# Projecting the first group's keys ahead of its queries, and copying the first two groups' position rows without DRAM

## The diff under test

In the first opening step the keys of group 0 are projected before the tokens are turned and the queries projected. For this the weight of the keys and the context are split earlier on VectorE and ScalarE, and all that follows for group 0 is done in the order keys, queries (the counts of the semaphores with it: nth_part). For groups 0 and 1 SyncE copies the position rows straight from posp into the stacks, in three copies for each side and half in place of one load from pos_scr; the position rows of these groups are no longer stored to DRAM, and those of groups 2 to 7 are stored as before. The count that a stack's semaphore is to reach changes accordingly (stack_dmas). The diff:

```diff
--- before.py
+++ after.py
@@ -65,6 +65,7 @@
 LAG = 2
 UP_TMP, DOWN_TMP = 4, 2
 STACK_DMAS = 8
+FIRST_STACK_DMAS = STACK_DMAS + 2 * (PARTS - 1)
 
 
 FACTOR_AT = [HC * (2 ** (k + 1) - 2) for k in range(BLOCK_STAGES)]
@@ -457,6 +458,10 @@
             last_group = Group(G - 1, G - 1, 0)
             eng.wait_ge(bank_free[1][c], use(1, "output", last_group) + 1)
 
+        def nth_part(g, n):
+
+            return 4 * g.n + ((n + 2) % 4 if g.start == 0 else n) + 1
+
         flat = "p a b -> p (a b)"
         made_pieces = [(blocks[1][1 - last_block].rearrange(flat), None)]
         made_pieces += [tuple(w[:, c:c + HC // 2, :].rearrange(flat) for w in (w2h, w2l)) for c in (0, HC // 2)]
@@ -477,6 +482,10 @@
         def bank_is_full(eng, s, name, g, c):
 
             eng.wait_ge(bank_full[s][c], use(s, name, g) + 1)
+
+        def stack_dmas(stacks):
+
+            return FIRST_STACK_DMAS + STACK_DMAS * (stacks - 1) if stacks > 0 else 0
 
         def round_of(g):
 
@@ -512,7 +521,7 @@
                 def store_parts(g, pieces):
 
                     for n in pieces:
-                        wait_apart(sp, parts_done, 4 * g.n + n + 1)
+                        wait_apart(sp, parts_done, nth_part(g, n))
                         side, m = n // 2, n % 2
                         sp.dma_start(part_scr[g.start % 2, side, m].rearrange("a p n -> p a n"),
                                      parts[:, n]).then_inc(parts_stored[n], 16)
@@ -527,7 +536,7 @@
                             sp.wait_ge(pos_split, 1)
                             load_ones(1)
                         if g.start == 2:
-                            sp.wait_ge(pos_stored, 64)
+                            sp.wait_ge(pos_stored, 32)
                     for side in range(2):
                         wait_apart(sp, parts_stored[2 * side + half], 16 * (g.n + 1))
                     if attend is not None:
@@ -545,11 +554,16 @@
                     if g.start == 0 and half == 0:
 
                         sp.wait_ge(pos_split, 1)
-                        store_positions(0, 2)
-                        sp.wait_ge(pos_stored, 32)
                     for side, st, _ in sides:
                         to = st[:, half].rearrange("p h n -> p (h n)")
                         row = 6 * HD + (PARTS if side == 0 else 0)
+                        if g.start < 2:
+
+                            rows = HEADS * g.n + HH * half
+                            for a in range(PARTS):
+                                sp.dma_start(st[row + a:row + a + 1, half], posp[rows:rows + HH, side, a, :])\
+                                    .then_inc(stack_in[r][half], 16)
+                            continue
                         sp.dma_start(to[row:row + PARTS],
                                      pos_scr[side, :, bass.ds(g.n, 1), half * HH:(half + 1) * HH].rearrange("a g h n -> a (g h n)"))\
                             .then_inc(stack_in[r][half], 16)
@@ -570,7 +584,7 @@
                             sp.wait_ge(parts_stored[c], 16 * G)
                         sp.dma_start(wet[:], w_exp_t).then_inc(wet_in, 16)
                     if value:
-                        store_parts(value, (2, 3))
+                        store_parts(value, (2, 3) if value.start else (0, 1))
                     if maxima and attend:
                         move_max(maxima, 0)
                     if value:
@@ -580,7 +594,10 @@
                     if maxima and attend:
                         move_max(maxima, 1)
                     if maxima and maxima.start == 1:
-                        sp.wait_ge(pos_stored, 64)
+                        sp.wait_ge(pos_stored, 32)
+                        for r in range(2):
+                            for half in range(2):
+                                sp.wait_ge(stack_in[r][half], 16 * stack_dmas(1))
                         sp.dma_start(down_x[:], w_con).then_inc(wc_in, 16)
                     if butterfly == "up blocks":
                         sp.wait_ge(grow, BLOCK_STAGES - 1)
@@ -599,8 +616,8 @@
                     if g:
 
                         for half in range(2):
-                            wait_apart(sp, stack_in[g.start % 2][half], 16 * STACK_DMAS * round_of(g))
-                        store_parts(g, (0, 1))
+                            wait_apart(sp, stack_in[g.start % 2][half], 16 * stack_dmas(round_of(g)))
+                        store_parts(g, (0, 1) if g.start else (2, 3))
                     if maxima and maxima.start == 0:
                         sp.wait_ge(masked_ready, 1)
 
@@ -626,7 +643,7 @@
                 pipeline(sp, step)
                 for r in range(2):
                     for half in range(2):
-                        sp.wait_ge(stack_in[r][half], 16 * STACK_DMAS * G // 2)
+                        sp.wait_ge(stack_in[r][half], 16 * stack_dmas(G // 2))
                 for n in range(GB):
                     sp.wait_ge(max_in[n], 32 * G)
                 with sp.Fori(0, G) as g:
@@ -648,7 +665,7 @@
                 def third_parts(g, pieces):
 
                     for n in pieces:
-                        wait_apart(pool, part2_done, 4 * g.n + n + 1)
+                        wait_apart(pool, part2_done, nth_part(g, n))
                         nc.gpsimd.tensor_tensor(part(n, 2), rest[:, n % 2], part(n, 1), ALU.subtract)\
                             .then_inc(parts_done, 1)
 
@@ -683,7 +700,7 @@
                 def step(butterfly, maxima, attend, project, value):
                     keys_ahead = value and not attend
                     if keys_ahead:
-                        third_parts(value, (2, 3))
+                        third_parts(value, (2, 3) if maxima else (0, 1))
                     if project and not value:
                         norm_rstd(pool, project.n)
                         pool.wait_ge(xn_done, 1)
@@ -709,7 +726,7 @@
                             .then_inc(ctx_split[0], 1)
                         if project.start == 0:
                             norm_rstd(pool, 1)
-                        third_parts(project, (0, 1))
+                        third_parts(project, (0, 1) if project.start else (2, 3))
                         if project.start == 1:
                             nc.gpsimd.memset(values[1][:], 1.0).then_inc(ones_ready, 1)
 
@@ -761,6 +778,12 @@
 
                     act.wait_ge(pair_full[c], at(pair_table, "attn", g) + 1)
                     nc.scalar.activation(attn_parts(butterfly)[0][:, c, :], PAIR_BANK[c], ACT.Copy).then_inc(a_high, 1)
+
+                def take_ctx(g):
+
+                    act.wait_ge(ctx_in, 16 * (g.n + 1))
+                    for c in range(2):
+                        nc.scalar.activation(ch[:, c], ctx_raw[:, c], ACT.Copy).then_inc(ctx_high, 1)
 
                 def take_values(g, c):
                     bank_is_full(act, 1, "value", g, c)
@@ -837,9 +860,9 @@
                             attn_high("up mixes", before(attend), 1)
                         if attend and i >= 2 and i % 2 == 0:
                             take_heads(attend, i // 2 - 1)
-                        if value and i < 2:
+                        if value and value.start and i < 2:
                             first_part(value, 2 + i)
-                        if value and 2 <= i < 4:
+                        if value and value.start and 2 <= i < 4:
                             second_part(value, i)
                         if maxima and i in (4, 6):
                             take_rows(maxima, i // 2 - 2)
@@ -850,6 +873,8 @@
                             take_product(PRODUCT_TURNS.index(i))
                     if attend:
                         take_heads(attend, GB - 1)
+                    if project and project.start == 0:
+                        take_ctx(project)
                     if project:
                         for c in range(2):
                             bank_is_full(act, 0, "turn_x", project, c)
@@ -872,13 +897,15 @@
                     if attend:
                         for c in range(1 if butterfly == "up mixes" else 2):
                             attn_high(butterfly, attend, c)
-                    if project:
-
-                        act.wait_ge(ctx_in, 16 * (project.n + 1))
-                        for c in range(2):
-                            nc.scalar.activation(ch[:, c], ctx_raw[:, c], ACT.Copy).then_inc(ctx_high, 1)
-                        if project.start == 0:
-                            take_weights((2, 3))
+                    if project and project.start:
+                        take_ctx(project)
+                    if project and project.start == 0:
+                        for n in (2, 3):
+                            first_part(project, n)
+                        take_weights((2,))
+                        for n in (2, 3):
+                            second_part(project, n)
+                        take_weights((3,))
                     if butterfly == "up blocks":
                         take_blocks(1)
```

(29 more changed lines are left out.)

## The program it belongs to

```python
def attention(query, keys, values, query_pos, key_pos, mask):
    Q, K, V = query @ W_q.T, keys @ W_k.T, values @ W_v.T         # each split in 16 heads
    scores = einsum(Q, K) / sqrt(16) - slope * (query_pos - key_pos)
    scores = where(mask == 0, -inf, scores)
    e = exp(scores - max(scores))
    return (e / (1 + sum(e))) @ V, then @ W_o.T

x = x + attention(layernorm(x), ctx, ctx, ...)
h = gelu(butterfly(layernorm(x) @ W_exp + b_exp) + up_bias)
x = x + butterfly(h) @ W_con + b_con + down_bias
```

## The kernel as it stood

| | before |
|---|---|
| time, median of 3 runs | 492.18 us (491.37 to 492.66) |
| time of the profiled execution | 492.46 us |
| its span | 490.7 us |
| mean granted TensorE clock | 0.988 |

### Profiler output for the unedited kernel

One profiled execution on the slowest core, in us unless ns is written; L12 is line 12 of the kernel. 1 busy time (PEld: TensorE's weight loads), 2 busy tenths in 40 slices (PEclk: granted clock), 3 DMA queues, 4 the chain that ended last, 5 costly groups with the idle time before them and its releaser, 6 DMA issues.

```text
span 490.7 us, 11099 instructions
## 1 busy us (share of the span) xinstructions
PE 455.4 (93%) x4244; PEld 379.4 (77%) x4244; DVE 317.1 (65%) x648; ACT 279.8 (57%) x533; POOL 185.2 (38%) x323
## 2 busy tenths in 40 slices
PE   7693999999999999998978989999999999999995
PEld 3552766878878787886856768989898989898994
DVE  4886678786887968769497676454545453535342
ACT  3451276587776877666478875444535353545441
POOL 3526135277675867744058512030303030303010
PEclk9989799999999999999999999999999999999999
DMA  8988897989769495878920000010101010100101
GB/s 278 300 246 195 257 257 247 262 253 218 204 191 237 144 231 150 206 182 292 240 51 7 2 1 1 1 44 1 43 1 44 0 44 0 44 13 31 41 5 45
DMA packets 28935, 61.48 MB, mean 125 GB/s; under 512 B 5091, under 2 KB 22243, under 8 KB 25315
## 3 DMA queue, kind: packets, MB, share of 16 engines
q1 hardware_dynamic: 28722, 60.74, 44.7%
q10 hardware_dynamic: 162, 0.04, 0.1%
HBM read 42.80 MB, written 17.56 MB: 123 GB/s over the span
## 4 chain that ended last, share of the span: by engine, by line
PE 70%; DMA 9%; DVE 8%; POOL 4%; SPq 4%; ACT 2%; issue 2%; DVEq 0%; POOLq 0%
PE psum L1455 19%; PE psum L1436 18%; PE psum L1243 14%; PE psum L1184 6%; PE psum L1199 4%; SPq L543 2%; DMA part_scr<-project_mem 2%; DVE neg_max L926 2%; DMA project_mem<-in_down_factors 2%; DMA attend_mem<-max_rows 2%; PE psum L1220 2%; PE psum L1209 2%; POOL project_mem L678 2%; DMA attend_mem<-pos_scr 1%; PE psum L1271 1%
## 5 line engine op out<-in xcount | busy, mean ns | idle before, releaser
L1130 DVE TENSOR_TENSOR attend_mem<-odd_stack_mem,attend_mem 128x512 fp32r<-128x512 f32 x64 | 50.7, 795 | 78.1 <-ACT attend_mem L902 78.1
L1455 PEld LDWEIGHTS psum<-attend_mem,attend_mem 128*128 128x128 f32 x768 | 97.6, 191 | 4.2 <-issue 0.5
L1455 PE MATMUL psum<-attend_mem,attend_mem 128*128 128x256 f32 x768 | 100.0, 283 | 0.1
L1436 PE MATMUL psum<-project_mem,value_mem 128*128 128x512 f32 x384 | 98.1, 396 | 1.4 <-DVE project_mem L387 1.4
L901 ACT ACTIVATE odd_stack_mem<-psum,hid_bias 128x512 f32<-128x512 f32 x64 | 44.0, 687 | 96.9 <-PE psum L1436 95.0
L926 DVE TENSOR_REDUCE neg_max<-psum 128x4 f32<-128x512 f32 x128 | 81.8, 682 | 16.6 <-PE psum L1184 15.9
L1436 PEld LDWEIGHTS psum<-project_mem,value_mem 128*128 128x128 f32 x384 | 68.7, 188 | 14.8 <-DVE project_mem L387 1.6
L719 POOL TENSOR_TENSOR odd_stack_mem<-x_all,bias_sum 128x1024 f32<-128x1024 f32 x8 | 19.4, 2430 | 150.8 <-DMA out_x<-odd_stack_mem 133.7
L743 ACT ACTIVATE exps_mem<-psum 128x512 f32<-128x512 f32 x128 | 68.8, 592 | 7.6 <-PE psum L1184 7.6
L1184 PE MATMUL psum<-attend_mem,attend_mem 102*128 102x128 bf16 (+1 forms) x512 | 44.2, 225 | 3.7 <-DVE project_mem L951 1.1
L652 POOL TENSOR_TENSOR project_mem<-project_mem,project_mem 128x512 bf16<-128x512 f32 x32 | 36.9, 1164 | 25.2 <-ACT project_mem L788 25.2
(11 more groups left out here) (116 smaller groups left out, 732.6 us busy)
## 6 DMA issues: line engine op xcount, KB each, us to landing
part_scr<-project_mem SPq DMA_DIRECT2D x32, 384.0 KB, 5.2
attend_mem<-part_scr SPq DMA_DIRECT2D x16, 384.0 KB
odd_stack_mem<-part_scr SPq DMA_DIRECT2D x16, 384.0 KB
x_all<-in_x SPq DMA_DIRECT2D x8, 512.0 KB, 6.8
project_mem<-in_ctx_t SPq DMA_DIRECT2D x8, 512.0 KB, 7.4
attend_mem<-part_scr SPq DMA_DIRECT2D x16, 256.0 KB
odd_stack_mem<-part_scr SPq DMA_DIRECT2D x16, 256.0 KB
out_x<-odd_stack_mem SPq DMA_DIRECT2D x8, 512.0 KB, 2.9
```

What stands on the lines that cost most here:

```text
L1130: nc.vector.tensor_tensor(gl[:, buf], gf[:, buf], gh[:, buf].bitcast(F32), ALU.subtract)\
L1436: last = nc.tensor.matmul(HB[c % HID_BUFS], w[:, k, cols], t[:, k, :], start=(n == 0), stop=(n == 5))
L1455: last = nc.tensor.matmul(Y[b // 2][:, (b % 2) * DM:(b % 2 + 1) * DM], t[:, c % HID_BUFS, tok], w[:, c, :], start=(c == 0 and i == 0 and b ...
```

## On the chip

| | before | after |
|---|---|---|
| time, median of 4 runs | 492.38 us (491.37 to 492.66) | 500.82 us (497.33 to 503.07) |
| span of the profiled execution | 490.7 us | 499.4 us |
| mean granted TensorE clock | 0.988 | 0.974 |

A forecast was written before the change was run, and what follows sets the result against it. TensorE, 93% busy, was taken to set the end; the opening's 3.8 us loss, with a little perhaps back from the clock, carried nearly one for one from 492.38 to 495.4 us, range 490.5 to 499.5.

The forecast's parts named there:

- the start of the keys: Opening, group 0: normalising to 12.9 us, clear to 14.7, context's low part to 16.0, where the keys begin.
- The sum: Opening chain, ending at VectorE's fifth maxima: start at about 54.4 us and not 50.6, 3.8 us lost.
- VectorE's chain: Rest of VectorE's opening, second group's parts included: about 7 us later, first maxima at 48 us instead of 40.91.
- one for one: Whole kernel: TensorE hardly waits from about 50 us, so moving the first scores moves the end nearly equally.
- The first stack loads: SyncE, opening: they start near 35 us instead of 28.1, because GpSimd makes the queries' third parts later.
- the clock of the projections: TensorE, opening: no projection clock loss named; only a little gain from a better clock in the scores (0.70, 50-60 us).
- the cost of a copy: SyncE, stack loads: 0.28 us to issue each; six copies for two add at least 1.1 us per half.
- A gain of 4 to 5 us of SyncE's time: SyncE, opening: removes a 4.8 us wait and 1.05 us of position-store issues, less the added copies' issue time.

## Looking back

### Why the prediction was wrong

The kernel was forecast to take 495.4 us, 490.5 to 499.5, and slower with a chance of 0.67; it took 500.82. The direction was right and so was the chain up to the start of the keys, but the forecast loss of 3 us was less than half of the 8.4 that came. The sum ended in 3.8 us lost where VectorE takes its first maxima of the second half, 54.4 us instead of 50.60. Two steps failed. Those maxima came at 56.56, 6.0 us late, because VectorE's chain was 9.3 us behind and not 7. And the loss then grew on the way to the end, to 6.7 us at the second group's first scores and 8.7 at the end of the span, where the prediction carried it over one for one.

**The main cause.** With the keys first, GpSimd's list of instructions is in the wrong order for them. The keys need the low part of the context, which stood behind a clear that waits for the normalised tokens, and the third parts of the keys stood behind the reciprocal deviation of the second group. With the new order alone the kernel took 500.20 us, and with the copies alone 492.22, against 492.38 before: the order is all of the loss. With the clear moved behind the low part the changed kernel took 496.90 us, and with the deviation moved behind the keys' parts as well 492.52. (In the profiled execution of the last, TensorE's clock also held through its wait before the keys, which is worth 1.6 us, and the keys started 0.7 us earlier; the other 3.0 of the 5.25 us by which their third parts came earlier are the deviation's place.) So the loss doesn't lie in projecting keys first as such, but in what GpSimd was made to do ahead of what TensorE, and then the store, waited for. The deviation held up more than the stores. The chain of work in the changed kernel (start, duration in us) runs from it to the new copies:

```profile
26.16 1.05 POOL rstd L364
27.21 1.13 POOL project_mem L669
...
28.44 0.69 DVE project_mem L978
29.14 0.87 DVE value_mem L1040
...
30.05 5.49 PE psum L1277 x24
...
38.98 1.24 DVE down_mem L1062
...
40.23 0.75 SPq L564
```

VectorE's next step (L978) stood behind the keys' third parts (L669), and behind it the low part of the values' weight (L1040), for which TensorE waited 4.1 us. The values, the turn of the second group's tokens and VectorE's last step for the position rows (L1062) followed from there.

The Trainium skill (Perfetto Trace Analysis, Per-engine timelines, Tensor Engine Instruction) says that GpSimd, like VectorE and ScalarE, takes its instructions strictly first in, first out; the trace agrees, with the context's high part ready at 10.8 us and its low part made from 14.69, right behind the clear.

**Right: the start of the keys.** The sum (weight split, context split, normalising to 12.9 us, clear to 14.7, low part to 16.0) came out to the tenth: the trace has 16.01 us. The first stack loads were forecast near 35 us and came at 35.65, but no sum stood behind that number, and the two terms ahead of it were off: the keys took 1.5 us longer than forecast and the queries began at 22.94, not near 21.7. That it fits is in part luck.

**Missed: the clock of the projections.** The sum took the keys at 2.9 us, from a stretch at full clock. In the changed kernel TensorE waited 7.01 us before them. The windows of the changed kernel (columns: stretch, its length, busy us and instructions of TensorE, its weight loads, VectorE, ScalarE and GpSimd, then granted clock, DMA share and GB/s):

```profile
12.00:16.00 4.00, 0.00 (x0) 0.00 (x0) 0.86 (x3) 0.00 (x0) 3.03 (x2) 0.53 1.15 202
16.00:20.00 4.00, 3.99 (x11) 3.24 (x12) 0.00 (x0) 0.00 (x0) 0.00 (x0) 0.62 0.93 373
20.00:24.00 4.00, 3.68 (x21) 2.41 (x21) 2.45 (x5) 3.08 (x6) 0.00 (x0) 1.00 0.38 156
```

and of the kernel before:

```profile
12.00:16.00 4.00, 4.00 (x18) 3.27 (x19) 3.85 (x11) 2.50 (x6) 1.55 (x3) 1.00 1.25 183
```

The clock fell from 2.4 to 1.2 GHz within the idle stretch, and the keys took 4.44 us. The values of the first group waited 4.1 us for their weight's low part and then took about 5.5 us (30.05 to 35.5) instead of 3.0, in a stretch, 28 to 40 us, of mean clock 0.72 (0.97 before). Neither this wait nor the 4.0 us that keys and values lost by the clock stood in the sum. The turn of the second group's tokens, which stood behind them, began at 35.33 instead of 24.52, 10.8 us later. The Trainium skill (TensorE: Matmul & The Clock Gate, Part 1, What's actually happening) says that the throttled state is the default and that activity releases it; this trace agrees in that the clock fell in the wait and came back during the keys. The prediction spoke of the clock only as something that might help.

**Missed: how far the rest of the opening slips.** Forecast was that VectorE's chain comes 7 us later and its first maxima at 48 us; they came at 50.21, 9.3 us later. What followed was as forecast: VectorE took the maxima of the first half without a pause in 6.35 us (forecast 6.45) and began those of the second half at 56.56, 6.0 us later than before (50.60), not 3.8. So the slip of 7 us was the term that was too small. TensorE's scores of the second half started 5.85 us later: VectorE freed their bank at 55.17 us, and the last of the stack's transfers let TensorE go on at 55.38. The two limits met, and the forecast had only the first.

**Missed: the cost of a copy.** It was taken at 0.28 us, from the loads of position rows out of DRAM. The copies take 0.635 us each (median), so six of them 4.2 us and not 1.7. SyncE's wait for the position store, which they remove, was 4.4 us (32.96 to 37.35) and not 4.8. A gain of 4 to 5 us of SyncE's time was forecast, with the extra issues of one half only; with those of both halves its own prices leave 3.2 us (4.4 + 1.05 - 2.2). With the copies alone SyncE was through with the first group's stack at 44.49 us, 1.9 later than before. The scores of the second half still started 3.3 us earlier (46.26 for 49.53): the last part piece was issued 1.5 us earlier (by 40.33 for 41.80), and TensorE went on 5.9 us after that, not 7.7. Pieces and position rows are waited for together, so the rows' own share of this can't be read off.

**Missed: that an earlier start is worth its time at the end.** The prediction began with the sentence that what moves the first scores moves the end nearly one for one. It failed both ways. With the copies alone the attention of the first group started 4.9 us earlier and 0.2 us of it were left when its output was read. With both parts, a delay of 5.1 us at the same start was 6.3 us at the output. With the clear moved behind the low part the attention started only 0.25 us later than in the kernel before (64.89 for 64.64), and yet the span was 4.4 us longer. The end goes with the first scores of the second group. Here they are in the kernel before and in the changed one:

```profile
65.39 0.61 PE L1184 MATMUL psum<-odd_stack_mem,odd_stack_mem 102*128 102x128 bf16 x8
```

```profile
72.12 0.62 PE L1218 MATMUL psum<-odd_stack_mem,odd_stack_mem 102*128 102x128 bf16 x8 [1.43 <-DMA odd_stack_mem<-down_mem]
```

Against the kernel before they start 6.7 us later with both parts, 8.0 with the order alone, 4.2 with the clear moved, 1.75 earlier with the copies alone and 0.8 earlier with clear and deviation moved; the spans of the same executions are 8.7, 6.5 and 4.4 us longer and 0.3 and 0.6 us shorter. In all eight kernels these scores start 11.7 to 13.7 us after SyncE issues the first load of that stack, and that issue came only 1.9 us earlier with the copies alone (51.56 for 53.46).

So the gain is lost in the wait for the second group's stack: with the queries first, TensorE waits for it 3.03 us with twelve copies for that stack and 4.78 us with its position rows through DRAM, and the clock falls (0.66 and 0.72 in 60 to 70 us). Since it was later with less issuing of its own, the issue time of that stack's copies isn't its cause. In the kernel before, without any copies, TensorE went on with that stack at 65.39 us, between the two (63.64 and 66.34), so the first group's copies don't explain it either: with them and the second group's rows through DRAM it was 1.0 us later, with both groups copied 1.75 us earlier. Whether the transfers that stand before it do, or the way of the second group's parts through DRAM, no run separates, and this stays open.

**The last three microseconds.** In the profiled execution of the changed kernel the delay grew from 6.3 to 9.3 us in the next step. The list of TensorE's waits between 102 and 130 us has one line,

```profile
PE psum L1218 <- DMA odd_stack_mem<-max_rows: 1.6, 1, 1.6
```

and the clock was 0.72 in 114 to 120 us, which is 1.7 us of clock lost (0.28 of 6 us); together 3.3. With the order alone the same delay grew by only 1.0 us (7.3 to 8.3), and with both parts but the second group's position rows through DRAM not at all (10.9 at both places), though that kernel took 502.62 us. So it is shown for this one execution of a kernel whose times spread from 497.33 to 503.07 us, and no part of the change is shown to cause it.

### What to carry to other kernels

When two pieces of work change places on one engine, write down the list of every other engine that feeds them, and ask for each input what stands in front of it there: here a clear and a small power on GpSimd, 1.8 and 1.05 us of work, stood in front of 8 us of the kernel's time because they wait for things of their own (a part of the 8 is TensorE's clock). Take a matmul's duration from a stretch with the clock that it will have, so with the idle time in front of it in mind. A round trip that is removed from an opening is worth what the next group's loads leave of it, so follow the chain one group further than the change reaches: here the end moved with the second group's first scores, within 2 us, and not with the first group's attention.

### What the runs showed of the hardware

A copy of 8 rows of 1 KB from eight partitions into one took SyncE 0.635 us to issue, against 0.27 us (median) for a load of three rows of 8 KB from DRAM: the number of bytes doesn't order the issue times.

The pair of loads from DRAM whose issue ended at 42.61 us in the kernel before let TensorE go on only at 49.53, 6.9 us later, while the last copy in the changed kernel, issued by 52.89 us, let it go on at 55.38, 2.5 us later. In both, the next group's context and its parts were issued right behind, so these don't set the two apart. Nor is it the time of one transfer, since TensorE waits for the part pieces as well: from the issue of the last piece (by 41.80 and 48.74 us) it is 7.7 and 6.6 us.

The 12 matmuls of the keys took 2.93 us at a granted clock of 1.00, and 4.44 us after 7.01 us of idle time, in which the clock had fallen (0.53 in 12 to 16 us).
